# An early-fusion kernel on eight cores: one comparison per rank, ScalarE's square-root table, query weights centred later, and another order of the second layer

## The chip, the cores and the metric

The program runs on the eight NeuronCores of one Trainium2 chip, every core on two of sixteen images, with no exchange between cores. The time is the device time in microseconds of the slowest core. A core has TensorE (matmuls and transposes, results in eight PSUM banks), VectorE, ScalarE (activations by table), GpSimd and a queue on SyncE that issues the DMAs. In profile rows they are PE (its weight loads PEld), DVE, ACT, POOL and SPq.

## What is computed

```
h  = [tokens(Haar wavelet maps of the image, resized to 8x8) , txt]      # 192 x 64 per image
# layer 0
h  = h + softmax(xn xn^T / 8) xn          with xn = layernorm(h)
x  = layernorm(h);  w = x wr + br         # routing weight of each of 192 rows
sel = the 95 rows with the largest w (ties: the earlier row first)
h  = h + x + [row in sel] * w * (gelu(x w1 + b1) w2 + b2)
# layer 1
q,k,v = projections of layernorm(h): 16 query heads, one key/value head, RMS norm, rotary angles
a  = causal softmax(q k^T / 8) within a window of 128, times v
h  = h + a wo
h  = h + relu(expert(layernorm(h)))       # one of 32 experts, the router's largest
```

A core holds its two images as three tiles of 128 rows: tiles 0 and 1 are the first 128 rows of either image, tile 2 the last 64 of both. `ORDER = (0, 2, 1)` is the order in which the second layer takes them: where a function has an argument `n`, it means the n-th in this order, and `k` is a half of the sixteen heads.

## The kernel before

Nothing is scheduled by a program. Each engine's block ends in one list of calls written by hand, and this list is the engine's order; engines meet through counting semaphores only. An instruction that waits holds everything behind it on its engine. All loads are issued at the start on one queue: `pixels`, `first`, `txt`, `wqkv` (to `w_raw`), `route`, `ropes`, `masks`, `weights`.

*First layer.* TensorE turns pixels into tokens (`rows`, `columns`, `tokens`); VectorE norms them to `xa`; `first_transposed` and ScalarE give `xaT`; `first_scores`, `first_exponentials`, `first_contexts` are the attention; `attended` and `second_normed` give `xf`, and `second_transposed` with a copy gives `xfT`. `routes` multiplies the routing vector, repeated over 128 rows, so that each row of a bank holds all 192 weights of its image. `own_routes` picks each row's own weight (`wcol`), and `ranks` counts those before it. `first_hidden(n)`, `gelu(n)`, `first_bias` and `first_outputs(n)` are the dense part; `processed` joins both into `h` (tile `h0`).

*Query and key weights.* `centred(i)` multiplies `w_raw` by the centring matrix (a layernorm's mean taken into the weights), and `split_weights(i)` splits the product into a high and a low part in a rounded format (`w_hi`, `w_lo`), so that later matmuls run in that format without loss.

*Second layer.* `residual_transposed`, `residual_high`, `residual_low` make `xhl`; `queries(n, k)` and `keys_values(n)` fill the banks; `query_rope` (two VectorE products of 512 columns) and GpSimd's `rotate` turn them; `squares` sums each head's squares, by ScalarE with an accumulator for n = 0 and 1 (eight instructions of 64 columns) and by VectorE for n = 2; `query_roots`, `inverse_roots`, `scale` norm them. `keys_scaled` ends in `kk`. After transposes come high and low parts (`high`, `low`, `keys_high`, `keys_low`). `scores(n, u)` with `row_max(n, u)` find each row's maximum; `maxima_transposed`, `maxima` and a DMA put these as a row into `hot`; `exponents(n, e)` then computes scores anew, transposed, with the maximum subtracted; `probabilities`, `contexts(n, m)`, `contexts_transposed`, `projected(n)` follow.

*Last part.* `residual`, `normed`, `logits`, `picked`, `picks_transposed`, `hidden_inputs`, `hidden_picks`, `outputs` are the experts, for tiles 0 and 1 together and then tile 2. Argument `g` is 0 or 1.

`warm_...(n)` are n matmuls of `idle` data whose result nobody reads. A table load of ScalarE (ACT_TABLE_LOAD) stands where a function of another set follows; `load_set(f, n)` is a dummy activation that makes it happen at that place.

In the rows the helpers `mm` (L790) and `transposed` (L802), `copy` (L633) and `load_set` (L636) stand for all that they issue, so operations are told apart by tiles.

Of the kernel before, what the change touches and what calls it, by code (L numbers as in the profile page):

```python
# [5 lines left out]
ALU = mybir.AluOpType  # L6
# [15 lines left out]
NT = 3  # L22
# [9 lines left out]
FAR = 2.0 ** 100  # L32

# [30 lines left out]
DIVIDED_BY = ("dve", "dve", "dve", "dve", "dve", "dve", "dve", "dve", "dve")  # L64
C_HEADS = ((0, 6), (6, 11), (11, 16))
# [3 lines left out]
def early_fusion(nc, pixels, first, wqkv, route, ropes, masks, weights, txt, out):  # L69
    with ExitStack() as ctx:  # L70
# [10 lines left out]
        B_ROWS, B_COLS, B_TOK, B_XT1, B_S01, B_S2, B_CTX, B_XT2 = range(8)  # L81
        B_ROUTE, B_ROUTE2, B_H1, B_Y, B_CW = 0, 6, (2, 4), 5, (1, 3, 7)
# [3 lines left out]
        B_MT, B_C, B_X, B_WO = (7, 7, 2), (6, 7), (0, 1), (2, 3)  # L86
# [17 lines left out]
        idle, fold, side = sb("idle", [P, 512], BF16), sb("fold", [P, D]), sb("side", [P, 2])  # L104
# [7 lines left out]
        wcol, eq, rank, wsel = sb("wcol", [P, NT]), sb("eq", [P, NT, T]), sb("rank", [P, NT]), sb("wsel", [P, NT])  # L112
# [28 lines left out]
        up = signals("set_idle", "set_act", "set_pool", "set_side", "set_ones", "set_hot", "set_fold", "set_mask", "set_far", "set_one", "set_vone", "set_v", "cw_pe", "set_hi", "set_lo", "set_wqk",  # L141
# [3 lines left out]
                    "wcol_dve", "equal_dve", "rank_dve", "wsel_dve", "h1_pe", "h1_act", "y_pe", "hx_pool", "h_dve")  # L145
# [3 lines left out]
        q = signals("q_pe", "rope_dve", "rot_pool", "sq_act", "ssq_dve", "sdq_act", "rq_dve", "m_dve", "m_pool", "t_pe", "hi_act",  # L149
# [14 lines left out]
        def summed(n, k):  # L164

            if SUMMED_BY[n] == "act":
                return q["sq_act"], nth(n, k)
            return q["ssq_dve"], 2 * SUMMED_BY[:n].count("dve") + k + 1
# [50 lines left out]
        def _(sp):  # L219
# [22 lines left out]
        def _(gp):  # L242
# [70 lines left out]
            masks_rounded(), one_hots(), sums_of_inputs(), rotate(0, 0), rotate(0, 1), rotate(1, 0), values(), scale(1, 0)  # L313
            rotate(1, 1), diagonal_low(), rotate(2, 0), scale(2, 0), rotate(2, 1), diagonal_high(), repaired(0), far_rounded()
# [3 lines left out]
        def _(ve):  # L318
# [50 lines left out]
            def split_weights(i):  # L369

                src, cols = ((bank[B_CW[0]], slice(0, 512)), (bank[B_CW[2]][:, 0:128], slice(1024, 1152)),
                             (bank[B_CW[1]], slice(512, 1024)))[i]
# [3 lines left out]
                ve.tensor_tensor(w_lo[:, cols], src, w_hi[:, cols].bitcast(F32), ALU.subtract).then_inc(up["set_lo"], 1)  # L376

# [974 lines left out]
```

## Time and profile before

| | us |
|---|---|
| three timed runs | 93.06, 95.32, 91.16 (median 93.06) |
| profiled execution | 91.1 |
| its slowest core, first to last instruction | 89.3 |
| its eight cores | 86.4 to 89.3 |
| busy on the slowest core: TensorE, VectorE, ScalarE, GpSimd | 73.3, 53.1, 41.6, 19.7 |

The busy time of TensorE includes 82 warm-up matmuls. Shares of busy time are means over stages that differ; each stage has to be read by what ended its waits. The granted clock is TensorE's, as a share of 2.4 GHz.

### The profile page before, as it was taken

The numbers are of one execution on the slowest core, as the hardware profiler recorded it, in microseconds if no ns is written. First come the engines' busy times: TensorE is split into PE (matmuls) and PEld (weight loads), VectorE is DVE, ScalarE is ACT, GpSimd is POOL, SyncE is SP. The second block draws the span as 40 slices with busy tenths as digits, with TensorE's granted clock in tenths as the row PEclk, the third lists the DMA queues.
The fourth block names the chain that finished last, engine by engine and source line by source line (L and its number), as shares of the span: only waits on it lengthen the run. The fifth ranks groups of instructions, "written<-read, shape, count | busy, mean of one in ns | idle before, by whom it ended". The sixth has DMA issues, their size and how long they took to land.

```text
span 89.3 us, 2209 instructions; the slowest of 8 cores (86.4 to 89.3 us)
## 1 busy us (share of the span) xinstructions
PE 73.3 (82%) x863; PEld 56.0 (63%) x863; DVE 53.1 (59%) x169; ACT 41.6 (47%) x134; POOL 19.7 (22%) x33
## 2 busy tenths in 40 slices
PE   3999986998945009985999798789899997889990
PEld 2853772856634008764778577767689887576980
DVE  5139537587899998998885407573016219472631
ACT  6014971254879995723811343342840381515210
POOL 4000294200057305993940000020000000000000
PEclk9999999999999985899655559999999999999999
DMA  1889930000000000000000000000000000000001
GB/s 37 126 218 321 330 124 0 0 4 0 7 0 4 0 0 0 0 0 0 2 2 0 0 0 11 0 0 2 2 7 0 7 0 7 0 0 4 0 7 44
DMA packets 1578, 2.83 MB, mean 32 GB/s; under 512 B 592, under 2 KB 1248, under 8 KB 1568
## 3 DMA queue, kind: packets, MB, share of 16 engines
q1 hardware_dynamic: 1568, 2.69, 11.3%
q8 instruction: 7, 0.11, 0.5%
q14 instruction: 3, 0.02, 0.1%
HBM read 2.57 MB, written 0.10 MB: 30 GB/s over the span
## 4 chain that ended last, share of the span: by engine, by line
PE 54%; DVE 25%; ACT 11%; issue 5%; DMA 2%; SPq 1%; DVEq 0%; ACTq 0%
PE pair L790 45%; PE pair L802 8%; ACT p L744 5%; DVE qa L516 4%; DVE qb L516 2%; DVE negm L548 2%; DMA hot<-mT 2%; DVE on L561 2%; ACT L636 1%; ACT oT L633 1%; DVE sums L343 1%; DVE qa L532 1%; DVE xhl L453 1%; DVE h L397 1%; DVE ssq L522 1%
## 5 line engine op out<-in xcount | busy, mean ns | idle before, releaser
L790 PE MATMUL pair<-idle 128*128 128x256 bf16 x82 | 13.1, 301 | 1.5 <-DVE idle L319 1.5
L744 ACT ACTIVATE p<-pair 128x1024 f32<-128x1024 f32 (+1 forms) x7 | 6.3, 901 | 12.5 <-PE pair L790 12.5
L790 PEld LDWEIGHTS pair<-idle 128*128 128x128 bf16 x82 | 8.2, 108 | 3.6 <-DVE idle L319 1.5
L273 POOL TENSOR_TENSOR qa<-qa,qb 128x512 f32<-128x512 f32 x6 | 7.6, 1274 | 9.8 <-DVE qb L516 9.8
L548 DVE TENSOR_REDUCE negm<-pair 128x4 f32<-128x768 f32 (+2 forms) x8 | 7.6, 956 | 3.4 <-PE pair L790 3.4
L790 PE MATMUL pair<-vz,p 128*64 128x65 f32 x128 | 8.5, 226 | 0.5 <-DVE on L561 0.5
L790 PE MATMUL pair<-vx,p 128*64 128x65 f32 x128 | 8.6, 226 | 0.0
L790 PEld LDWEIGHTS pair<-vz,p 128*64 128x64 f32 x128 | 7.5, 141 | 1.4 <-issue 0.8
L554 DVE RECIPROCAL rec<-pair 128x5 f32<-128x5 f32 (+1 forms) x9 | 1.7, 189 | 10.9 <-PE pair L790 10.9
L790 PEld LDWEIGHTS pair<-vx,p 128*64 128x64 f32 x128 | 7.5, 140 | 0.4 <-issue 0.4
L723 ACT ACTIVATE sq<-pair 128x64 f32<-128x64 f32 x32 | 6.6, 237 | 0.5 <-DVE qb L516 0.4
L636 ACT ACT_TABLE_LOAD x5 | 6.4, 1283 | 0.8 <-PEq L1314 0.7
L633 ACT ACTIVATE oT<-pair 128x512 f32<-128x512 f32 x6 | 3.5, 599 | 6.6 <-PE pair L802 6.6
L723 ACT ACTIVATION_READ_ACCUMULATOR sq<-pair 128x1 f32 x32 | 6.5, 224 | 0.0
L790 PEld LDWEIGHTS pair<-kH,qH 64*128 64x128 f32 x48 | 4.2, 218 | 3.0 <-DVE negm L548 2.1
L790 PE MATMUL pair<-kH,qH 64*128 64x128 f32 (+2 forms) x48 | 5.1, 319 | 1.3 <-DVE negm L548 1.2
L802 PE MATMUL pair<-fst,qa 128*128 128x128 f32 x24 | 5.5, 382 | 0.0
L802 PE MATMUL pair<-fst,kk 128*128 128x128 f32 x3 | 0.9, 440 | 5.4 <-DVE kk L494 5.4
L802 PEld LDWEIGHTS pair<-fst,qa 128*128 128x128 f32 x24 | 4.2, 199 | 1.2 <-issue 0.9
L561 DVE TENSOR_TENSOR on<-pair,rec 128x320 f32<-128x320 f32 (+1 forms) x9 | 4.6, 514 | 0.3
L790 PE MATMUL pair<-w_hi,xhl 128*128 128x512 f32 (+1 forms) x9 | 3.6, 415 | 1.3 <-DVE xhl L453 1.3
L516 DVE TENSOR_TENSOR qa<-pair,rps 128x512 f32<-128x512 f32 x6 | 4.1, 683 | 0.0
(167 smaller groups left out, 160.4 us busy)
## 6 DMA issues: line engine op xcount, KB each, us to landing
wts<-weights SPq DMA_DIRECT2D x1, 960.0 KB, 8.7
rts<-route SPq DMA_DIRECT2D x1, 481.0 KB, 5.7
w_raw<-wqkv SPq DMA_DIRECT2D x1, 320.0 KB, 4.8
mk_raw<-masks SPq DMA_DIRECT2D x1, 224.0 KB, 6.7
rps<-ropes SPq DMA_DIRECT2D x1, 208.0 KB, 5.9
fst<-first SPq DMA_DIRECT2D x1, 132.0 KB, 2.3
h<-txt SPq DMA_DIRECT2D x1, 96.0 KB, 3.4
hot<-mT SPq DMA_DIRECT2D x6, 4.0 KB
```

The costliest lines, as they stand in the source:

```text
L273: gp.tensor_tensor(x, x, y[:, :, ::-1], ALU.add).then_inc(q["rot_pool"], 1)
L343: ins = ve.bn_stats(sums[:, n, t, :], src[:, t, :])
L516: ins = ve.tensor_tensor(dst[:, t, 8 * k:8 * k + 8, :].rearrange("q h (i c) -> q h i c", c=2), x, angle[:, t, :, :].unsqueeze(1).broadcast ...
L548: ve.tensor_reduce(negm[:, t, :, f, lo:lo + pairs], src, AX_X, ALU.max, negate=True).then_inc(c["s_dve"], 1)
L554: ve.reciprocal(rec[:, v, 0:src.shape[1]], src[:, :, D]).then_inc(c["rec_dve"], 1)
L561: ve.tensor_tensor(dst, src[:, :, 0:D], rec[:, v, 0:w].unsqueeze(2).broadcast_to([P, w, D]), ALU.mult).then_inc(c["o_dve"], 1)
L633: return ac.activation(dst, src, ACT.Copy)
L636: ac.activation(scrap[:, n:n + 1], zeros[:, 0:1], function)
L723: ins = ac.activation(sq[:, k, cols], src[:, cols], ACT.Square, accum_out=ssq[:, ORDER[n], 8 * k + h:8 * k + h + 1])
L744: ac.activation(dst, src, ACT.Exp).then_inc(c["e_act"], 1)
L790: return pe.matmul(dst, lhsT, rhs, start=start, stop=stop, skip_group_check=True)
L802: return pe.transpose(dst, src, ident)
```

## The change

1. **Ranks.** Before, `before` held 1 where the other row comes first and 0 elsewhere; three `is_equal` operations multiplied by it, and three `is_gt` operations added to them. Now `before` holds `LEVEL` = -2^-126 or 0, and one operation per tile asks whether `row - own` is greater than it. `routes`, `own_routes` and `ranks` are cut by tile, each tile in a bank of its own and with its own count.
2. **Weights.** `wqkv` comes as 128 rows of 768 columns (queries 0 to 511 with keys, values and the centring matrix in the upper 64 rows, queries 512 to 1023 with the same in the lower), not 64 rows of 1280. `keys_centred` stands behind the first transposes, both `centred` behind the first contexts, and both `split_weights` behind `second_normed`.
3. **ScalarE.** The three `residual_high` follow each other without a table load between them. The square root's table is loaded behind the first squares and `key_squares`; for the exponentials there is no `load_set` any more, so that the table loads directly ahead of the first `probabilities`. `squares(0, 0)`, `squares(1, 0)` and `key_squares` no longer wait for the ropes, which in turn wait for them.
4. **Second layer.** Another order on all four engines, below. The two DMAs per tile that write the maxima's rows are one, onto partitions 63 and 127.
5. **Warm-ups.** 61 in place of 82; `idle` is half as wide.

```diff
+LEVEL = -2.0 ** -126
+SQUARES_FIRST = ((0, 0), (1, 0),)
+ROPE_ORDER = ((1, 0), (1, 0), (0, 1))
+KEY_SQUARES_FIRST = True
...
-        w_raw, w_hi, w_lo = sb("w_raw", [D, 1280]), sb("w_hi", [P, 1152], F32R), sb("w_lo", [P, 1152], F32R)
+        w_raw, w_hi, w_lo = sb("w_raw", [P, 768]), sb("w_hi", [P, 1152], F32R), sb("w_lo", [P, 1152], F32R)
...
-                for g in range(2):
-                    row = 64 * g + 63
-                    sp.dma_start(hot[row:row + 1, ORDER[n], :, :, :].bitcast(F32).rearrange("o f h t -> o (f h t)"),
-                                 mT[8 * g:8 * g + 8, n, :].bitcast(F32)).then_inc(m_row[f"m_row{n}"], 16)
+                sp.dma_start(hot[63:P:64, ORDER[n], :, :, :].bitcast(F32).rearrange("o f h t -> o (f h t)"),
+                             mT[:, n, :].bitcast(F32)).then_inc(m_row[f"m_row{n}"], 16)
...
+            def ranks(t):
+                ve.wait_ge(a["wcol_dve"], t + 1)
+                ve.scalar_tensor_tensor(over[:, t, :], rows[t], wcol[:, t:t + 1], before[:, t // 2, :], ALU.subtract,
+                                        ALU.is_gt, accum_out=rank[:, t:t + 1]).then_inc(a["rank_dve"], 1)
...
             def key_rope():
                 ve.wait_ge(b["kv_pe"], NT)
+                if KEY_SQUARES_FIRST:
+                    ve.wait_ge(b["sqk_act"], 1)
...
             def squares(n, k):
                 src = bank[B_Q[n][k]]
-                ac.wait_ge(q["rope_dve"], nth(n, k))
+                ac.wait_ge(q["q_pe"], nth(n, k))
+                if (n, k) not in SQUARES_FIRST:
+                    ac.wait_ge(q["rope_dve"], roped(n, k))
...
             def centred(i):
+                h = slice(64 * i, 64 * i + 64)
...
-                mm(dst, w_raw[:, 1152:1280], w_raw[:, cols], True, True).then_inc(up["cw_pe"], 1)
+                mm(bank[B_CW[i]], w_raw[h, 640:768], w_raw[h, 0:512], True, True).then_inc(up["cw_pe"], 1)
+
+            def keys_centred():
+                pe.wait_ge(ld["ld_q"], 16)
+                mm(bank[B_CW[2]][:, 0:128], w_raw[0:D, 640:768], w_raw[0:D, 512:640], True, True).then_inc(up["cwk_pe"], 1)
...
-            load_set(ACT.Exp, 1), first_exponentials(0), first_exponentials(1), load_set(ACT.Sqrt, 0), deviation(1)
+            load_set(ACT.Exp, 1), first_exponentials(0), first_exponentials(1), load_set(ACT.Sqrt, 2), deviation(1)
...
-    c["before"] = (j < own).reshape(P, 2 * T)
+    c["before"] = np.where(j < own, LEVEL, 0.0).reshape(P, 2 * T)
```

TensorE, feed-forward part of the first layer; `xfT,rts` with 384 columns is `first_hidden`, the narrower ones are `routes`, `rts,h1T` is `first_outputs`. Before:

```order
L790 MATMUL pair<-idle 128x256 x7
L790 MATMUL pair<-xfT,rts 64x128 x2
L790 MATMUL pair<-xfT,rts 64x64 x2
L790 MATMUL pair<-xfT,rts 64x128 x2
L790 MATMUL pair<-xfT,rts 64x64 x2
L790 MATMUL pair<-xfT,rts 64x128 x2
L790 MATMUL pair<-xfT,rts 64x64 x2
L790 MATMUL pair<-xfT,rts 128x384
L790 MATMUL pair<-idle 128x256 x8
L790 MATMUL pair<-xfT,rts 128x384
L790 MATMUL pair<-rts,xfT 64x64 x6
L790 MATMUL pair<-rts,h1T 64x64 x12
```

and now:

```order
L820 MATMUL pair<-idle 128x256 x5
L820 MATMUL pair<-xfT,rts 128x384
L820 MATMUL pair<-xfT,rts 64x128 x2
L820 MATMUL pair<-xfT,rts 64x64 x2
L820 MATMUL pair<-xfT,rts 64x128 x2
L820 MATMUL pair<-xfT,rts 64x64 x2
L820 MATMUL pair<-xfT,rts 64x128 x2
L820 MATMUL pair<-xfT,rts 64x64 x2
L820 MATMUL pair<-xfT,rts 128x384
L820 MATMUL pair<-rts,xfT 64x64 x6
L820 MATMUL pair<-rts,h1T 64x64 x12
```

`first_hidden(0)` comes ahead of the routes, and the eight idle matmuls between the two hidden products are gone.

ScalarE, from the first layer's Gelu's end to the keys' high part; `sq` are the squares of the queries, `ksq` of the keys, `sd`, `sdk`, `sdq` the roots. Before:

```order
L633 ACTIVATE xhl<-pair 64x128
L636 ACT_TABLE_LOAD
L636 ACTIVATE scrap<-zeros 128x1
L633 ACTIVATE xhl<-pair 64x128 x2
L640 ACTIVATE sd<-mv,ln_eps 128x3
L723 ACTIVATE sq,ssq<-pair 128x64 x16
L688 ACTIVATE ksq<-pair 128x192
L701 ACTIVATE sdq<-ssq,eps_q 128x16
L723 ACTIVATE sq,ssq<-pair 128x64 x8
L694 ACTIVATE sdk<-ssk,eps_q 128x1 x3
L723 ACTIVATE sq,ssq<-pair 128x64 x8
L633 ACTIVATE kH<-pair 128x384
```

and now:

```order
L660 ACTIVATE xhl<-pair 64x128 x3
L754 ACTIVATE sq,ssq<-pair 128x64 x8
L717 ACTIVATE ksq<-pair 128x192
L667 ACT_TABLE_LOAD
L667 ACTIVATE sd<-mv,ln_eps 128x3
L754 ACTIVATE sq,ssq<-pair 128x64 x8
L723 ACTIVATE sdk<-ssk,eps_q 128x1 x3
L730 ACTIVATE sdq<-ssq,eps_q 128x16
L754 ACTIVATE sq,ssq<-pair 128x64 x8
L660 ACTIVATE kH<-pair 128x384
L754 ACTIVATE sq,ssq<-pair 128x64 x8
L660 ACTIVATE vz<-vs 64x3x64
```

The load stands behind the first eight squares, the keys' squares ahead of it, and the roots stand behind two blocks of eight squares, not behind two (the queries') and three (the keys').

VectorE, head of the second layer, from the queries' first rope to `kk`; `qa`, `qb` are a rope, `ka`, `kb` that of the keys. Before, the last rows of it:

```order
L407 TENSOR_SCALAR wqk<-rps 128x64
L409 TENSOR_TENSOR wqk<-wqk,rps 128x64
L481 TENSOR_TENSOR ka<-ka,kb 128x192
L527 RECIPROCAL rq<-sdq 128x16
L485 TENSOR_REDUCE ssk<-ksq 128x3
L516 TENSOR_TENSOR qa<-pair,rps 128x512
L516 TENSOR_TENSOR qb<-pair,rps 128x512
L489 RECIPROCAL rk<-sdk 128x3
L494 SCALAR_TENSOR_TENSOR kk<-ka,rk,wqk 128x128 x3
L532 TENSOR_TENSOR qa<-qa,rq 128x512
```

and now, from the last rope ahead of the keys:

```order
L542 TENSOR_TENSOR qa<-pair,rps 128x512
L542 TENSOR_TENSOR qb<-pair,rps 128x512
L486 RECIPROCAL rs<-sd 128x3
L509 TENSOR_REDUCE ssk<-ksq 128x3
L353 MEMSET vz 64x4 x2
L531 TENSOR_TENSOR vs<-pair,rs 128x192
L499 TENSOR_TENSOR ka<-pair,rps 128x192
L499 TENSOR_TENSOR kb<-pair,rps 128x192
L505 TENSOR_TENSOR ka<-ka,kb 128x192
L553 RECIPROCAL rq<-sdq 128x16
L513 RECIPROCAL rk<-sdk 128x3
L518 SCALAR_TENSOR_TENSOR kk<-ka,rk,wqk 128x128 x3
```

Two ropes that stood ahead of `kk` (`query_rope(1, 0)` and `(2, 0)`) now stand behind it, and `vs` ahead of it.

## Rows read from the trace of the kernel before

**Rows 1.** cores: span from first to last instruction, mean granted clock

```profile
core 0: 87.0 us, clock 0.961
...
core 4: 89.3 us, clock 0.924
```

**Rows 2.** busy us (instructions), granted clock, DMA share, GB/s: core 0, then core 4

```profile
33.50:43.00 9.50, 8.65 (x54) 6.73 (x56) 8.17 (x16) 4.47 (x13) 6.45 (x8) 0.68 0.00 0
...
43.00:53.00 10.00, 9.50 (x46) 6.95 (x44) 5.31 (x9) 3.67 (x6) 2.62 (x4) 0.51 0.00 1
```

**Rows 3.** chain of waits, core 4: start, us, what

```profile
53.42 0.64 SPq L233
...
54.10 1.77 DMA hot<-mT
...
63.88 6.21 PE pair L790 x140
```

**Rows 4.** timeline of TensorE, core 0, first layer: start, us, operation, waits

```profile
7.25 1.12 PE L790 MATMUL pair<-w_raw 64*128 64x512 f32 x2 [0.38 <-DMA w_raw<-wqkv]
...
16.70 2.07 PE L790 MATMUL pair<-xfT,rts 65*64 65x128 f32 x26
18.60 1.04 PE L790 MATMUL pair<-idle 128*128 128x256 bf16 x8
19.48 0.81 PE L790 MATMUL pair<-xfT,rts 65*128 65x384 f32 x2
...
20.78 1.04 PE L790 MATMUL pair<-rts,h1T 128*64 128x64 f32 x24
```

**Rows 5.** timeline of VectorE, core 0, first layer

```profile
7.73 0.54 DVE L356 TENSOR_SCALAR xa<-h,mv,rs 128x64 f32<-128x64 f32 x2
...
15.57 0.68 DVE L374 CAST w_hi<-pair 128x512 fp32r<-128x512 f32 x1
...
18.09 0.29 DVE L419 CUSTOM_DVE_ANT_0 diag<-pair,fst 128x128 f32<-128x128 f32 x1 [1.11 <-PE pair L790]
...
19.02 1.07 DVE L429 SCALAR_TENSOR_TENSOR eq<-pair,wcol,rts 128x192 f32<-128x192 f32 x3
...
21.26 0.16 DVE L438 SCALAR_TENSOR_TENSOR wsel<-rank,wcol 128x3 f32<-128x3 f32 x1
21.97 0.67 DVE L445 SCALAR_TENSOR_TENSOR h<-pair,wsel,hx 128x64 f32<-128x64 f32 x3 [0.55 <-PE pair L790]
```

**Rows 6.** timeline of VectorE, core 0, head of the second layer

```profile
26.04 0.69 DVE L516 TENSOR_TENSOR qa<-pair,rps 128x512 f32<-128x512 f32 x1
...
27.25 0.68 DVE L516 TENSOR_TENSOR qa<-pair,rps 128x512 f32<-128x512 f32 x1
...
32.63 0.88 DVE L494 SCALAR_TENSOR_TENSOR kk<-ka,rk,wqk 128x128 f32<-128x128 f32 x3
```

**Rows 7.** costliest groups, page: busy us, mean ns of one, idle before

```profile
L790 PE MATMUL pair<-idle 128*128 128x256 bf16 x82 | 13.1, 301 | 1.5 <-DVE idle L319 1.5
...
L723 ACT ACTIVATE sq<-pair 128x64 f32<-128x64 f32 x32 | 6.6, 237 | 0.5 <-DVE qb L516 0.4
```

**Rows 8.** timeline of ScalarE, core 0, before the first exponentials

```profile
43.98 1.28 ACT L636 ACT_TABLE_LOAD   x1
...
47.96 1.02 ACT L744 ACTIVATE p<-pair 128x1024 f32<-128x1024 f32 x1 [1.99 <-PE pair L790]
```

**Rows 9.** timeline of TensorE, core 0, second layer

```profile
33.56 0.90 PE L802 MATMUL pair<-fst,kk 128*128 128x128 f32 x3 [5.41 <-DVE kk L494]
...
38.54 1.11 PE L790 MATMUL pair<-kH,qH 64*128 64x128 f32 x8
...
46.72 0.50 PE L790 MATMUL pair<-qH,kH 64*128 64x512 f32 x2
...
53.70 0.50 PE L790 MATMUL pair<-qH,kH 64*128 64x512 f32 x2 [0.41 <-DMA hot<-mT]
```

**Rows 10.** timeline of VectorE, core 0, tail

```profile
76.24 0.30 DVE L594 MAX8 top<-pair 128x8 f32<-128x32 f32 x2 [1.61 <-PE pair L790]
```

More of the change, by code:

```diff
@@ L111, in early_fusion @@
         xf, xfT, hx = sb("xf", [P, NT, D]), sb("xfT", [D + 1, PT]), sb("hx", [P, NT, D])
-        wcol, eq, rank, wsel = sb("wcol", [P, NT]), sb("eq", [P, NT, T]), sb("rank", [P, NT]), sb("wsel", [P, NT])
+        wcol, over, rank, wsel = sb("wcol", [P, NT]), sb("over", [P, NT, T]), sb("rank", [P, NT]), sb("wsel", [P, NT])
         diag, h1T = sb("diag", [P, NT, P]), sb("h1T", [P, 2, PT])
@@ L620, in _ @@
-            deviation(), key_rope(), query_rope(1, 1), norm_weights(), keys_rotated(), inverse_roots(0), key_squares()
-            query_rope(2, 0), keys_scaled(), scale(0, 0), values(), scale(0, 1), inverse_roots(1), keys_low(), query_rope(2, 1)
-            query_squares(2, 0), low(0, 0), scale(1, 1), row_max(0, 0), query_squares(2, 1), row_max(0, 1), inverse_roots(2)
-            low(0, 1), row_max(1, 0), value_ones(), low(1, 0), row_max(1, 1), low(1, 1), scale(2, 1), row_max(1, 2), row_max(1, 3)
@@ new lines, in _ @@
+            split_key_weights(), attended(), second_normed(), split_weights(0), split_weights(1), own_routes(0), own_routes(1)
+            own_routes(2), ranks(0), ranks(1), ranks(2), selected(), processed(), residual_low(0), residual_low(1), norm_weights()
+            residual_low(2), moments(), query_rope(0, 1), query_rope(0, 0), query_rope(1, 1), deviation(), key_squares()
+            value_ones(), values(), key_rope(), keys_rotated(), inverse_roots(0), keys_scaled(), scale(0, 0), scale(0, 1)
@@ L1220, in _ @@
-            hidden_inputs(0, 0), logits(0), projected(2), picks_transposed(0), hidden_inputs(0, 1), hidden_inputs(0, 2)
-            hidden_inputs(0, 3), inputs_transposed(1), hidden_picks(0), warm_mid(1), logits(1), outputs(0, (0, 1))
+            warm_pixels(12), rows(), warm_tokens(2), columns(), warm_tokens(2), tokens(), warm_tokens(7), first_transposed(0)
+            first_transposed(1), keys_centred(), warm_first(5), first_scores(0), first_scores(1), first_contexts(), warm_first(2)
+            warm_first(7), centred(0), centred(1), second_transposed(), warm_first(5), first_hidden(0), routes(0), routes(1)
@@ new lines, in _ @@
+            routes(2), first_hidden(1), first_bias(), first_outputs(0), first_outputs(1), warm_route(1), residual_transposed(0)
+            residual_transposed(1), residual_transposed(2), queries(0, 0), keys_values(0), keys_values(1), queries(0, 1)
+            keys_values(2), queries(1, 0), queries(1, 1), keys_transposed(), queries(2, 0), queries_transposed(0, 0)
+            queries(2, 1), queries_transposed(0, 1), warm_exponents(1), warm_exponents(3), warm_exponents(2), scores(0, 0)
+            warm_exponents(7), scores(0, 1), queries_transposed(1, 0), maxima_transposed(0), warm_exponents(3), scores(1, 0)
@@ L1222, in _ @@
+            projected(1), contexts(2, 0), contexts(2, 1), contexts(2, 2), contexts_transposed(2, 0), inputs_transposed(0)
+            contexts_transposed(2, 1), logits(0), hidden_inputs(0, 0), projected(2), picks_transposed(0), hidden_inputs(0, 1)
+            hidden_inputs(0, 2), hidden_inputs(0, 3), inputs_transposed(1), hidden_picks(0), logits(1), outputs(0, (0, 1))
             hidden_inputs(1, 0), picks_transposed(1), hidden_inputs(1, 1), hidden_inputs(1, 2), hidden_inputs(1, 3)
```

203 lines of the change are left out of this document (101 added, 102 removed).

## The prediction

> **What bounds the kernel now.** I read the list of cores first. The slowest core, 4, spans 89.3 us, core 0 87.0 [rows 1]; the profiled execution took 91.1 us, so 1.8 us lie around the slowest span. The stretches say why core 4 is last: from 43 to 53 us its TensorE was granted 0.51 of full speed, that is the lower level, 1.2 GHz, nearly throughout; over the whole span its mean is 0.924 against core 0's 0.961 [rows 1, 2]. All working below is therefore on core 0. The three timed runs (91.16, 93.06, 95.32 us) have their median 1.96 us above the profiled execution.
>
> Next, the chain of waits and the timelines of each engine, stage by stage. In the first layer's feed-forward part the last wait is TensorE's: `h` starts at 21.97 us, while VectorE has had its ranks (`wsel`, 21.26 us, 0.16 long) ready for over half a microsecond [rows 4, 5]. In the head of the second layer VectorE is the bound: TensorE stood idle for 5.41 us until `kk` came [rows 9], and over the next stretch, 33.5 to 43 us, its granted clock was 0.68 [rows 2]. In the middle the maxima go ScalarE, DMA, TensorE (0.64 us of issue, then 1.77 us of DMA, ahead of the exponents) [rows 3]. From the last scores on TensorE bounds: 6.21 us of matmuls in one piece of the chain [rows 3].
>
> **First layer.** (a) `centred(0)` stood ahead of the first transposes and waited for the weights' DMA: it began at 7.25 us and took 1.12 [rows 4], so the transposes came at 8.37 though `xa` was complete at 8.27 and its first tile long before [rows 5]. Now a short `keys_centred` follows the transposes. I take 0.3 us earlier for `xaT`; bounds 0 and 0.5. The weights' tile grows from 320 to 384 KB, hidden behind the first moments. (b) The query weights are centred behind the first contexts, two 512-column products. Serial they are 2 x 1.12 = 2.2 us, or side by side (they use different halves of the rows) 1.1. Behind contexts and nine warm-ups that ends between 14.5 and 15.2 us, against `xf`, whose row-wise norms come at about 15 us: cost 0 to 0.3, taken as 0.
>
> The Trainium skill ("TensorE: Matmul & The Clock Gate", Part 3) says that matmuls in different row groups run concurrently; the exponents' first pair, on two halves of the rows, took 0.50 us together [rows 9], which fits it. By the skill the cost in (b) is 0, without it up to 0.3.
>
> (c) Their four VectorE splits of 0.7 us each (0.68 the cast [rows 5]) now stand together between `xf` and the routes: from about 15.3 us, 2.8 us long, to 18.1. Before, one pair stood there, and VectorE then idled until 18.09 [rows 5]. So they fill idle time, with no slack left. (d) The rank needs one comparison per tile: three `eq` operations, 1.07 us in a row [rows 5], are gone. Alone this is worth nothing, as TensorE was last. (e) It becomes worth something since TensorE's side shortens as well. `first_hidden(0)` stands ahead of the routes, so that Gelu's table load starts some 1.3 us earlier, and `warm_route(8)` is gone: from 18.60 to 19.48 us TensorE ran only warm-ups [rows 4]. Without them its own work is 1.90 (routes and one hidden, 16.70 to 18.60) + 1.30 (the other hidden and the bias, 19.48 to 20.78) + 1.04 (outputs [rows 4]) = 4.24 us, 0.88 less than now. Gelu (load 1.28 [rows 8], then 1.05 for both) ends before the outputs need it. VectorE's chain: 18.1 + 0.93 (own routes, 18.09 to 19.02) + 1.17 (three comparisons that add, with their reads: from the end of `eq`, 20.09, to 21.26 [rows 5]) + 0.16 = 20.36 us; TensorE's 16.4 (16.70 less the 0.3 of (a)) + 4.24 + 0.2 (its last result and VectorE's start) = 20.84. **Lead at `h`: 1.1 us** (bounds 0.6 and 1.5).
>
> **Second layer, head.** A query rope of one half tile costs 1.21 us (26.04 to 27.25 [rows 6]). Before, five of them stood ahead of `kk` (32.63 us); now three. That removes 2.42 us. Ahead of `kk` come instead `values` and `value_ones` (0.4 us), and a small wait before the first rope is gone. ScalarE's own side: the three high parts without a table load between them, then squares of one half tile (6.6 / 4 = 1.65 us [rows 7]), `key_squares`, the load (1.28 [rows 8]), `sd`, squares, roots: ready about 0.4 us before VectorE needs them. Lead at `kk`: 1.1 + 2.42 - 0.4 - 0.3 (ScalarE's roots, in case) = **2.8 us**.
>
> The ropes are not saved, only moved: one stands behind the scaled queries, ahead of `keys_low`, and two more ahead of `low(0,0)`. What is queued behind them: `keys_low`, for which `queries_transposed(0,1)` waits, and GpSimd's rotations, of which (2,1) and its scale are now last on GpSimd. There the slack is over 1 us by my walk. ScalarE is now the later one: `keys_high`, eight squares, the values' copies, roots and both high parts of query tile 0 come in a row, and `scores(0,0)` starts when these end, near 35.6 us. Before they started at 38.54 us, with TensorE at the lower level and behind seven warm-ups [rows 9]. Lead **2.9 us**. That TensorE's idle gap also moves ahead (24.7 to 30.6) lets the half-clock stretch end about when the scores start; if not, 0.5 to 1.0 us is lost.
>
> **Middle.** `exponents(0,0)` stands ahead of `scores(1,2)`, but the exponential's table load no longer runs in an idle stretch of ScalarE (43.98 us [rows 8]): it stands between `high(1,1)` and the first `p`. Walked forward, TensorE starts those exponents at 43.0 us (before 46.72 [rows 9]), ScalarE starts `p` at 44.8 (before 47.96 [rows 8]): lead **3.15 us**, of which the load took some 0.55. The skill ("ScalarE: Activation LUTs", What ACT_TABLE_LOAD costs) budgets about 2.7 us for a switch of table sets. This speaks against the move; by that figure the lead would be 1.7. The loads here take 1.28 us [rows 8], so I stay with 3.15.
>
> The two row DMAs become one with both partitions. The second of the pair was issued 0.64 us after the first [rows 3], so its landing comes up to 0.64 us sooner; if the merged one takes as long as both, 0. In exchange `scores(1,3)` and both last query transposes stand around it. `exponents(1,0)` started at 53.70 us, 0.41 after TensorE ran dry [rows 9]; now near 50.5: lead **3.2 us**. From here TensorE has the same work; only the order of contexts and exponents swaps, and `projected` ends 3.3 us earlier.
>
> **Tail.** `logits(0)` stands ahead of `hidden_inputs(0,0)`, and `xdT` is copied first. `top` at 76.24 us waited 1.61 us for TensorE [rows 10]; it gains 0.5, of which TensorE's own queue leaves 0.3; one warm-up less is 0.1. Lead 3.7.
>
> **Sum.** 1.1 (first layer) + 1.7 (to `kk`) + 0.1 + 0.25 + 0.05 + 0.1 + 0.4 = 3.7 us, less 0.1 for rounding waits in such a walk: 3.6. On the profiled execution: 91.1 - 3.6 = 87.5 us; on the median: 93.06 - 3.6 = 89.5. Which of them the next runs resemble nothing here shows, so the forecast is the middle, **88.5 us**.
>
> **Rivals.** *1. ScalarE takes over as the bound.* For: in the head it now starts squares before the ropes and has no gap from 22.9 us on; the table load has lost its cover. Against: what stands between the squares are short copies, and each is needed later than it is done in my walk. Price: the load in full, 1.28, and half of a block of squares, 0.8, so a lead of about 1.5: 89.6 to the profiled scale, 90.6 with the same middle. *2. The clock.* Twenty-one idle matmuls fewer keep TensorE busy (82 before [rows 7], 61 after). Core 4 paid 2.3 us for ten at the lower level [rows 1, 2]. If one core of eight spends the piece of 6.21 us [rows 3] at 1.2 GHz, it doubles: 6.2 us lost. The change is slower than before once a core loses more than 3.6 us so, that is over six tenths of this piece; slower by over 2% from 5.5 us on. A full loss gives 91.1 + 2.6 = 93.7. For: it did happen to one core; against: not to seven. *3. More than forecast.* Core 4's half-clock stretch doesn't come back (up to 2.3 us), and cores that waited longest for the weights lose that wait: 86 us. *4. The first layer doesn't move* since the splits delay the routes: VectorE at 18.1 has no slack. If the splits cost 0.9 us more, lead 2.7: 89.4.
>
> **How the numbers follow.** Forecast with rival 4, 0.62; rival 3, 0.14; rival 1, 0.16; clock, 0.08. The range runs from 86.0 (rival 3) to 91.5 (rival 1 by the median's scale) and leaves out most of the clock case. Within 2% (1.9 us) is about what a measurement here can't tell from no change. Faster by more: forecast, rivals 3 and 4, and a quarter of rival 1: 0.80; slower by more: 0.06; within: 0.14.
>
> **What would show it.** `h` should start near 20.9 us, with VectorE's `wsel` under half a microsecond earlier; `kk` near 29.8; the first scores near 35.6, released by ScalarE; the first `p` right behind a table load, near 44.8; mT's DMAs three in number, about 1.8 us each. Wrong would be: `p` or the scores later than their old times less 2 us, a wait of `routes` for VectorE, or a half-clock stretch over 50 to 68 us.

## Result: 87.3 us against 92.7, faster

The changed kernel took 87.28 us (median of four runs, 87.13 to 87.38), the kernel before 92.66 (91.16 to 95.32). The ratio is 0.952, with a 95% interval of 0.942 to 0.962; of the kernel before it uses only the two runs within 1.5% of its fastest, 91.16 and 92.26 us. The forecast was 88.5 us, range 86.0 to 91.5. The profiled execution took 87.32 us.

The list of cores, after. The columns are the span (first to last instruction) and the mean granted clock.

```profile
core 0: 85.3 us, clock 0.957
core 1: 83.1 us, clock 0.959
core 2: 82.4 us, clock 0.959
...
core 4: 82.9 us, clock 0.959
...
core 7: 85.5 us, clock 0.958
```

The eight cores fall into two groups: four span 82.4 to 83.1 us, four 85.3 to 85.5. In the other three runs it was the same with other cores, 11 long ones of 32 altogether and nothing between 83.3 and 85.3. No core has a mean clock as low as core 4's 0.924 in [rows 1]. So the time is that of a core of the upper group. I read a short core (2) for what the change does, and a long one (6) for what it costs.

TensorE of core 2, first layer to first contexts (start, us, operation, count, idle time before and its releaser), for [rows 4, 9]:

```profile
5.83 0.94 PE L820 MATMUL pair<-idle 128*128 128x256 bf16 x7
9.41 1.22 PE L820 MATMUL pair<-xaT 64*64 64x128 f32 x24
13.13 1.13 PE L820 MATMUL pair<-w_raw 64*128 64x512 f32 x4
16.16 2.91 PE L820 MATMUL pair<-xfT,rts 65*128 65x384 f32 x28
19.40 0.97 PE L820 MATMUL pair<-rts,h1T 128*64 128x64 f32 x24
...
30.36 0.90 PE L832 MATMUL pair<-fst,kk 128*128 128x128 f32 x3 [5.72 <-DVE kk L518]
35.54 0.66 PE L820 MATMUL pair<-kH,qH 64*128 64x128 f32 x8
42.42 0.50 PE L820 MATMUL pair<-qH,kH 64*128 64x512 f32 x2
45.02 0.47 PE L820 MATMUL pair<-kH,qH 64*128 64x192 f32 x4 [1.06 <-DVE negm L574]
49.48 0.42 PE L820 MATMUL pair<-qH,kH 64*128 64x512 f32 x2
```

VectorE of core 2, for [rows 5, 6, 10]:

```profile
15.15 0.68 DVE L390 CAST w_hi<-pair 128x512 fp32r<-128x512 f32 x1
17.79 0.28 DVE L442 CUSTOM_DVE_ANT_0 diag<-pair,fst 128x128 f32<-128x128 f32 x1
19.46 0.41 DVE L455 SCALAR_TENSOR_TENSOR over<-pair,wcol,rts 128x192 f32<-128x192 f32 x1
19.92 0.16 DVE L460 SCALAR_TENSOR_TENSOR wsel<-rank,wcol 128x3 f32<-128x3 f32 x1
20.53 0.67 DVE L467 SCALAR_TENSOR_TENSOR h<-pair,wsel,hx 128x64 f32<-128x64 f32 x3 [0.45 <-PE pair L820]
29.43 0.88 DVE L518 SCALAR_TENSOR_TENSOR kk<-ka,rk,wqk 128x128 f32<-128x128 f32 x3
...
71.40 0.30 DVE L620 MAX8 top<-pair 128x8 f32<-128x32 f32 x2 [1.18 <-PE pair L820]
```

ScalarE of core 2, for [rows 8]:

```profile
42.99 1.28 ACT L775 ACT_TABLE_LOAD   x1
44.29 1.02 ACT L775 ACTIVATE p<-pair 128x1024 f32<-128x1024 f32 x1
```

Against core 0 before, the lead grows along the kernel: 1.4 us at `h` (21.97 to 20.53), 3.2 at `kk` (32.63 to 29.43), 3.0 at the first scores (38.54 to 35.54), 4.3 at the first exponents (46.72 to 42.42), 3.7 at `p`, which now stands right behind its table load (47.96 to 44.29), 4.2 at the exponents of the second tile (53.70 to 49.48), 4.8 at `top`, and 4.6 at the end (spans 87.0 and 82.4).

Now the same matmuls on core 6, a long one:

```profile
10.78 2.18 PE L820 MATMUL pair<-xaT 64*64 64x128 f32 x24
14.98 2.10 PE L820 MATMUL pair<-idle 128*128 128x256 bf16 x9
17.01 1.32 PE L820 MATMUL pair<-w_raw 64*128 64x512 f32 x4
18.62 0.71 PE L820 MATMUL pair<-idle 128*128 128x256 bf16 x5
```

The 24 scores take 2.18 us in place of 1.22; an idle matmul takes 0.23 us, and from 18.62 on 0.14. Every core begins at the lower rate: the first twelve idle matmuls take 2.74 us, 0.23 each, on core 2 as on core 6. Core 2 left it near 4.5 us, core 6 only while the centring ran, at 17 us. Below, this moment is called the rise. `h` started at 23.72 us on core 6, 3.2 later than on core 2. Behind that both run alike: `kk`, scores, exponents and `p` are each 3.2 us later (32.63, 38.73, 45.61 and 47.48). The granted clock does not show it:

```profile
10.00:13.00 3.00, 2.96 (x28) 2.30 (x26) 0.29 (x1) 1.46 (x3) 0.00 (x0) 1.00 0.65 236
```

That row is core 6 from 10 to 13 us (busy time and instructions of TensorE, its weight loads, VectorE, ScalarE, GpSimd; granted clock; DMA share; GB/s). The clock column reads 1.00 where every matmul takes its double time. The Trainium skill ("TensorE: Matmul & The Clock Gate", Part 1, Seeing it yourself) warns that the recorded clock events can be unreliable. The durations bear that out here: 1.00 was recorded where the matmuls took double their time.

### The profile page after: what moved, and what is told of

Same layout as the page of the kernel before. It is cut to its first block, busy times and chain, and to the rows that moved or that the text cites. A ratio compares the mean times of both kernels' runs of the same rounds, so it can differ in the third digit from the quotient of the medians.

```text
span 85.5 us, 2161 instructions; the slowest of 8 cores (82.4 to 85.5 us)
## 1 busy us (share of the span) xinstructions
PE 71.2 (83%) x842; PEld 53.4 (62%) x842; DVE 51.4 (60%) x166; ACT 41.3 (48%) x132; POOL 19.2 (22%) x33
## 4 chain that ended last, share of the span: by engine, by line
PE 65%; DVE 17%; ACT 11%; issue 4%; DVEq 0%; ACTq 0%
PE pair L820 58%; PE pair L832 6%; ACT sq L754 5%; DVE negm L574 5%; ACT p L775 2%; DVE on L587 2%; DVE qa L542 2%; DVE qb L542 1%; DVE qa L558 1%; DVE xa L373 1%; ACT sdk L723 1%; DVE kL L524 1%; DVE xd L610 1%; ACT L667 1%; DVE sums L597 0%
## 5 line engine op out<-in xcount | busy, mean ns | idle before, releaser
L820 PE MATMUL pair<-idle 128*128 128x256 bf16 x61 | 12.6, 361 | 1.2 <-DVE idle L336 1.2
L820 PEld LDWEIGHTS pair<-idle 128*128 128x128 bf16 x61 | 6.9, 125 | 3.8 <-DVE idle L336 1.2
L820 PE MATMUL pair<-kH,qH 64*128 64x128 f32 (+2 forms) x48 | 4.4, 285 | 2.3 <-DVE negm L574 2.0
L820 PEld LDWEIGHTS pair<-kH,qH 64*128 64x128 f32 x48 | 3.5, 186 | 3.7 <-DVE negm L574 2.7
L660 ACT ACTIVATE qH<-pair 128x512 fp32r<-128x512 f32 x6 | 3.3, 581 | 2.8 <-PE pair L832 2.8
L832 PE MATMUL pair<-fst,qa 128*128 128x128 f32 x24 | 4.5, 328 | 0.0
L832 PEld LDWEIGHTS pair<-fst,kk 128*128 128x128 f32 x3 | 0.5, 213 | 6.2 <-DVE kk L518 6.2
L280 POOL TENSOR_TENSOR hx<-h,xf 128x192 f32<-128x192 f32 x1 | 0.6, 592 | 16.7 <-DVE xf L373 16.7
```

The costliest lines, as they stand in the source:

```text
L660: return ac.activation(dst, src, ACT.Copy)
L820: return pe.matmul(dst, lhsT, rhs, start=start, stop=stop, skip_group_check=True)
L832: return pe.transpose(dst, src, ident)
```

## Experiments

Of a run's eight cores, those with neither an early nor a late stretch of long matmuls are its short cores; their span tells what an edit does to the chain, and the count of the others what it does to the clock. The runs fall into three series, each on a chip of its own (e1 to e4, e5 to e8, e9 to e12); the kernel before, measured beside each, had medians of 93.8, 92.6 and 92.35 us. The changed kernel was not measured again beside them.

### Where the long cores come from: e1 to e4

My theory was that the changed start lets cores miss the rise of the clock.

**e1**

```diff
-        idle, fold, side = sb("idle", [P, 256], BF16), ...
+        idle, fold, side = sb("idle", [P, 512], BF16), ...
...
-            warm_pixels(12), rows(), warm_tokens(2), columns(), warm_tokens(2), tokens(), ...
+            warm_pixels(10), rows(), warm_tokens(3), columns(), warm_tokens(3), tokens(), ...
```

> The changed kernel with the start as before the change: the idle tile 512 wide, and 10, 3 and 3 warm-ups around rows and columns (it has 12, 2 and 2 with a tile of 256 columns). Theory: the long cores of the changed kernel (85.3 to 85.5 us beside 82.4 to 83.1) are long because their matmuls stay at double length until about 17 us, and the changed warm-ups let that happen. Then no core is long here, all span 82.5 to 83.6 us, and the time is 84.6 to 85.4. Rival: the long cores come from something else in the first layer (the centring moved out of the wait for the weights, or a difference between cores): then one to five cores still span 85.3 to 85.8 and the time stays at 87.1 to 87.6.

87.49 us (87.36 to 87.69); 7 of 32 cores long, 85.6 to 85.9. The theory missed: with the old start, long cores stay. Whether seven of 32 is fewer than eleven, so few cores do not tell.

**e2**: `warm_pixels(12), ..., warm_tokens(3), ..., warm_tokens(3)`, idle tile 256 wide.

> The changed kernel with 12, 3 and 3 warm-ups in place of 12, 2 and 2, the idle tile 256 wide as in it. If what matters is how much TensorE does between rows, columns and tokens, no core is long: spans 82.5 to 83.8, time 84.7 to 85.6. If what matters is when the first warm-up starts (1.20 us now, 1.47 before), one to five cores stay long and the time is 87.1 to 87.7.

86.56 us: two runs without a long core at 85.48 and 85.55, two with one and two of them at 87.56 and 87.62. Three of 32, fewer, but not none.

**e3**

```diff
-        idle, fold, side = sb("idle", [P, 512], BF16), ...
+        idle, fold, side = sb("idle", [P, 256], BF16), ...
...
-            warm_pixels(10), rows(), warm_tokens(3), columns(), warm_tokens(3), tokens(), ...
+            warm_pixels(12), rows(), warm_tokens(2), columns(), warm_tokens(2), tokens(), ...
```

> The kernel before with only the start of the changed kernel: idle tile 256 wide, 12, 2 and 2 warm-ups. Theory: some cores then keep matmuls of double length in the first layer, and their span is 2 to 3 us longer than the others'; the time is 1 to 3 us over the kernel before, 93.5 to 95.5. Rival (the start is not the cause): no core shows it, and the time is that of the kernel before within 1%.

93.81 us, ratio 0.997 (0.983 to 1.010): no difference. But the trace has long cores in this old kernel too. TensorE of its core 2, span 90.2 us:

```profile
7.62 2.07 PE L790 MATMUL pair<-w_raw 64*128 64x512 f32 x2
...
11.88 2.19 PE L790 MATMUL pair<-xaT 64*64 64x128 f32 x24
```

The 27 runs of the kernel before itself have them too. In 74 of their 216 cores the mean clock shows a late stretch (0.945 or less), which can hide an early one. Of the other 142, by span and mean clock alone (90 us and more at 0.961 or above, as this core has), 22 are such, and 9 of 54 in e3. The profile of before happened to show none. So the early stretch is old. In the changed kernel it is more frequent, 11 of 32, and with the same start it was 11 of 32 in e7, 12 of 32 in e8, and 12 of the 28 cores of e5 without a late stretch. In the kernel before it was easily missed: 26 of the 27 runs also have a core held up late.

**e4**: `warm_pixels(8), ..., warm_tokens(3), ..., warm_tokens(3)`.

> The changed kernel with 8, 3 and 3 warm-ups: four fewer ahead of rows, one more in the two places behind. The pixels land before these warm-ups end, so rows can start up to 0.7 us sooner. If the warm-ups ahead of rows are what brings the short matmuls, more cores are long than in the changed kernel and the time is 86.5 to 87.5; if those between rows and tokens are, no core is long and the time is 84.2 to 85.2.

86.87 us (86.79 to 87.09); 9 of 32 long, at 84.8 to 85.3. The time fits the first alternative, but no more cores are long than in the changed kernel, so it doesn't decide between them. Against e2, which differs only in twelve warm-ups ahead of the pixels' product instead of eight, it is 9 long cores to 3: those ahead may matter too, but the counts are too small to show it.

### What brings a late core up: e6 to e8

**e6**

```diff
-            warm_pixels(12), rows(), warm_tokens(2), columns(), warm_tokens(2), tokens(), warm_tokens(7), first_transposed(0)
+            warm_pixels(12), rows(), warm_tokens(3), columns(), warm_tokens(3), tokens(), warm_tokens(11), first_transposed(0)
```

> The changed kernel with 12, 3, 3 and 11 warm-ups (it has 12, 2, 2 and 7): one more each behind rows and columns, four more ahead of the first transposes, where cores with short matmuls wait 0.65 us for xa anyway. Theory: a core is long when its matmuls have not become short by the end of these seven warm-ups, since what follows is small matmuls. More of them give the late cores their chance: no core is long in any run, spans 82.4 to 84.3, time 84.8 to 86.0. Rival: long cores do not depend on them; one to four per run span 85.5 to 86.5, time 87.3 to 88.3.

86.32 us (85.20 to 86.42, five runs). 34 of 40 cores span 82.2 to 83.8, the other six 84.4 to 84.6; none reaches 85. The expected 86.0 is missed by 0.3 us, since those six still lose 2 us. The profiled run had none (82.3 to 83.4 us). What they are is shown by e10 below, which has the same start. TensorE of its core 0, which spans 84.8 us where the shortest of that run spans 83.0:

```profile
6.66 2.53 PE L825 MATMUL pair<-idle 128*128 128x256 bf16 x11
...
10.39 0.72 PE L825 MATMUL pair<-idle 128*128 128x256 bf16 x5
```

The eleven still take 0.23 us each, the five behind them 0.14. So this core, too, missed the rise near 6 us, but it came up near 10 us and not near 17, and loses about 2 us in place of 3. That is what the added warm-ups bring. That they make late cores rarer is not shown: without a late stretch and at least 1.8 us over the shortest are 6 of 40 cores here, but 7, 9 and 7 of 32 in e9, e10 and e11.

Its short cores are as short as those of the changed kernel: the added warm-ups fit into the 0.65 us for which TensorE waited there.

**e7**

```diff
-            ... keys_centred(), warm_first(5), first_scores(0), first_scores(1), first_contexts(), ...
+            ... keys_centred(), warm_first(9), first_scores(0), first_scores(1), warm_first(4), first_contexts(), ...
```

> The changed kernel with its start unchanged, but nine warm-ups instead of five ahead of the first scores and four ahead of the first contexts, where the kernel before has four. If a core that missed the rise at about 6 us gets it here, its matmuls become short from about 11 us and its span is 84 to 85, so that the time is 86 to 86.8. If not, long cores span 85.6 to 86.6 and the time is 87.5 to 88.5.

88.69 us (88.36 to 89.04); 11 of 32 cores long, now at 86.5 to 87.2. The nine warm-ups take 2.10 us on core 1, at the lower rate to the last, and so do the four:

```profile
9.61 2.10 PE L820 MATMUL pair<-idle 128*128 128x256 bf16 x9
11.64 2.18 PE L820 MATMUL pair<-xaT 64*64 64x128 f32 x24
13.75 1.04 PE L820 MATMUL pair<-idle 128*128 128x256 bf16 x4
16.22 1.39 PE L820 MATMUL pair<-idle 128*128 128x256 bf16 x9
```

A core that missed the rise near 6 us doesn't get it here; the warm-ups only make it later, 88.69 us where the second alternative had 87.5 to 88.5. On this core the rise comes within the nine idle matmuls at 16.22 us (1.39 us in place of 2.10), ahead of the centring's products.

**e8**

```diff
-            ... warm_tokens(7), first_transposed(0)
+            ... warm_tokens(7), centred(0), first_transposed(0)
...
-            warm_first(7), centred(0), centred(1), second_transposed(), ...
+            warm_first(7), centred(1), second_transposed(), ...
```

> The changed kernel with one of the two 512-column products of the centring put back where the kernel before has it, between the tokens' warm-ups and the first transposes (it waits there for the weights' DMA, landing at 7 to 8.5 us). Theory: in the kernel before this product, or the wait at it, was what brought the late cores to short matmuls. Then no core is long, but h is 0.3 to 1.5 us later by the wait: spans 82.8 to 84.6, time 85.3 to 86.5. Rival: long cores stay, 85.5 to 87 us, time 87.5 to 89.

94.83 us (94.75 to 95.18), slower than the kernel before. Both theories missed. 12 of 32 cores span 92.9 to 93.4 us, one 87.7, the rest 82.4 to 83.8. Core 0:

```profile
8.28 2.07 PE L820 MATMUL pair<-w_raw 64*128 64x512 f32 x2 [0.38 <-DMA w_raw<-wqkv]
...
19.20 2.07 PE L820 MATMUL pair<-w_raw 64*128 64x512 f32 x2
...
35.82 0.63 PE L820 MATMUL pair<-w_hi,xhl 128*128 128x512 f32 x1
...
45.09 0.82 PE L820 MATMUL pair<-idle 128*128 128x256 bf16 x6
```

Its matmuls stay at the double length through the whole first layer and all queries, until about 45 us; it lost 10 us by the first scores (46.57 against 36.49 us on core 1). The row of its granted clock:

```profile
20.00:30.00 10.00, 10.00 (x74) 6.14 (x72) 5.26 (x21) 2.93 (x4) 4.11 (x4) 1.00 0.00 1
```

TensorE was busy for 10.00 of these 10 us, and did not come up. The product placed there doesn't help a late core. Nor is it the wait at it that holds the core down: cores 4 and 7 did not wait (their product stands right behind the warm-ups, at 7.87 and 7.83 us) and span 93.0 us all the same. In core 6 of the changed kernel the rise came while the two products ran side by side at 17 us; here one runs alone at 19.20 and none comes. But the pair is not needed for a rise. Core 0 of the changed kernel, also a long one, came up in the idle matmuls ahead of it:

```profile
14.99 1.88 PE L820 MATMUL pair<-idle 128*128 128x256 bf16 x9
16.80 1.13 PE L820 MATMUL pair<-w_raw 64*128 64x512 f32 x4
```

Why e8's cores stay down until 45 us is open.

### Late stretches at 1.2 GHz: e5 and e12

**e5** puts the second layer back: orders of all engines from `residual_transposed` on with their warm-ups, waits and banks, two row DMAs, `load_set(ACT.Exp, 1)`, ropes ahead of squares.

```diff
-SQUARES_FIRST = ((0, 0), (1, 0),)
-ROPE_ORDER = ((1, 0), (1, 0), (0, 1))
-KEY_SQUARES_FIRST = True
+SQUARES_FIRST = ()
+ROPE_ORDER = ((0, 1), (0, 1), (0, 1))
+KEY_SQUARES_FIRST = False
...
-            value_ones(), values(), key_rope(), keys_rotated(), inverse_roots(0), keys_scaled(), scale(0, 0), scale(0, 1)
...
+            deviation(), key_rope(), query_rope(1, 1), norm_weights(), keys_rotated(), inverse_roots(0), key_squares()
...
```

> The changed kernel with its second layer put back as before: orders of all five engines from the first query products on, two row DMAs, the exponential's table load behind the first maxima, ropes ahead of squares. Only the first layer's part of the change is left. My sum gave the first layer 1.1 us and the trace of the changed kernel shows 1.4 (h at 20.53 us beside 21.97). So cores whose clock is never lowered late should span 84.9 to 86.1 us (86.3 to 87.6 in the kernel before). Two views differ on the slowest core. If the late stretches at the lower clock level, which cost the kernel before another 1 to 7 us on some core in each run, come from the second layer's old order, they stay, and the time is 90.5 to 93. If they went with the first layer's changes, the mean granted clock is 0.955 to 0.962 on all cores and the time is 87.5 to 89.8.

90.47 us (90.32 to 93.00); shortest core 84.7. TensorE of its core 3:

```profile
36.47 0.66 PE L821 MATMUL pair<-kH,qH 64*128 64x128 f32 x8
...
44.51 0.50 PE L821 MATMUL pair<-qH,kH 64*128 64x512 f32 x2
```

So the first layer is worth 1.4 us on a short core (86.1 to 84.7, the shortest of all runs each), as at `h`, and the second another 2.5 (84.7 to 82.2): about 0.9 by the first scores, and 2.1 by the first exponents. The late stretches are back with the old order: core 1 (mean clock 0.939) was granted 0.51, 0.50 and 0.50 from 42 to 48 us, and in one run a core spanned 91.1 at 0.869. So the old second layer is enough to bring them, if less often than in the kernel before: 4 of 32 cores here, 18 of 56 in the runs of before beside it. The time lies at the lower edge of what this alternative had (90.5), and not for its reason. In three of the four runs (90.32 to 90.61) the slowest core is one with the early stretch, 88.5 to 88.8 us.

**e12** (from here on e6 is the base)

```diff
-            warm_exponents(7), scores(0, 1), queries_transposed(1, 0), maxima_transposed(0), warm_exponents(3), scores(1, 0)
-            queries_transposed(1, 1), scores(1, 1), warm_exponents(2), exponents(0, 0), scores(1, 2), scores(1, 3)
+            scores(0, 1), queries_transposed(1, 0), maxima_transposed(0), scores(1, 0)
+            queries_transposed(1, 1), scores(1, 1), exponents(0, 0), scores(1, 2), scores(1, 3)
```

> The base without the twelve warm-ups between the first scores and the first exponents (7, 3 and 2). In the kernel before, and in the one with its second layer, some cores had a second stretch at the lower clock level from 42 to 53 us; in the changed kernel none had one. If TensorE's sparser work between the first scores and the first exponents is what brings that stretch, some cores show a granted clock of 0.5 somewhere in 38 to 50 us, mean clock 0.92 to 0.94 and 1.5 to 4 us more: time 87.5 to 90.5. If the new order of scores, exponents and transposes keeps TensorE up by itself, all cores stay at 0.955 to 0.962 and the shortest are within 0.3 us of 82.3, time 86.0 to 86.6.

90.21 us (89.69 to 91.16), and every core of every run has a mean clock of 0.883 to 0.919. Cores 1 and 3, and 43 to 46 and 49 to 52 us of core 3:

```profile
core 1: 84.1 us, clock 0.919
...
core 3: 88.3 us, clock 0.884
```

```profile
43.00:46.00 3.00, 3.00 (x18) 2.21 (x18) 2.48 (x5) 1.95 (x3) 1.80 (x4) 0.50 0.00 0
...
49.00:52.00 3.00, 3.00 (x11) 2.41 (x12) 1.43 (x2) 0.81 (x3) 0.00 (x0) 0.50 0.00 0
```

Here the granted clock does show the level, 1.2 GHz. The first alternative came true on every core, and stronger than it was put. The twelve idle matmuls between the first scores and the first exponents, taken out together, are worth 3.4 to 3.9 us (89.69 and 90.21 against e6's 86.32, another series). The new order alone does not keep TensorE up.

### The terms of the sum: e9 to e11

**e9**

```diff
-            routes(2), first_hidden(1), ...
+            routes(2), warm_route(8), first_hidden(1), ...
```

> From here on the base is the variant with 12, 3, 3 and 11 warm-ups (shortest cores 82.2 to 82.5 us, median 86.3 us). This one puts warm_route(8) back between the routes and the second hidden product of the first layer. My prediction priced its removal at 0.88 us on TensorE's chain to h, which TensorE still ends last. Expected by it: h of a short core near 21.3 instead of 20.5, shortest cores 83.0 to 83.3 us, the time 87.0 to 87.4. Rival: VectorE's chain (wsel ends at 20.08) is the real end and hides half of it: h at 20.9, shortest cores 82.6 to 82.8.

86.85 us, 0.15 under the range; shortest core 83.0, within its own. VectorE of core 4:

```profile
19.77 0.16 DVE L460 SCALAR_TENSOR_TENSOR wsel<-rank,wcol 128x3 f32<-128x3 f32 x1
21.16 0.67 DVE L467 SCALAR_TENSOR_TENSOR h<-pair,wsel,hx 128x64 f32<-128x64 f32 x3 [1.23 <-PE pair L820]
```

From `wsel` to `h` it is 1.39 us instead of 0.61, so the eight warm-ups cost 0.78 (priced at 0.88).

**e10**

```diff
-                ve.scalar_tensor_tensor(over[:, t, :], rows[t], wcol[:, t:t + 1], before[:, t // 2, :], ALU.subtract,
-                                        ALU.is_gt, accum_out=rank[:, t:t + 1])
+                ve.scalar_tensor_tensor(over[:, t, :], rows[t], wcol[:, t:t + 1], before[:, t // 2, :], ALU.is_equal, ALU.mult)
...
+                ve.scalar_tensor_tensor(over[:, t, :], rows[t], wcol[:, t:t + 1], over[:, t, :], ALU.is_gt, ALU.add,
+                                        accum_out=rank[:, t:t + 1])
```

> The base with the ranks as before the change: an equality operation and a comparison per tile instead of one comparison. The prediction says that the single comparison is worth nothing alone and something only with TensorE's side shortened. Now that it is, three operations of 0.36 us each go on VectorE's chain, which has 0.45 us of slack at h: h 0.6 to 0.7 us later (21.1 to 21.2), shortest cores 82.8 to 83.1 us, time 86.8 to 87.1. Rival: TensorE still hides it, h at 20.5 to 20.7 and the shortest cores within 0.2 us of 82.3.

86.82 us, shortest core 82.9. Core 7:

```profile
17.65 0.28 DVE L442 CUSTOM_DVE_ANT_0 diag<-pair,fst 128x128 f32<-128x128 f32 x1
20.88 0.16 DVE L465 SCALAR_TENSOR_TENSOR wsel<-rank,wcol 128x3 f32<-128x3 f32 x1
21.07 0.67 DVE L472 SCALAR_TENSOR_TENSOR h<-pair,wsel,hx 128x64 f32<-128x64 f32 x3
```

`wsel` is 1.10 us later behind `diag` (3.23 instead of 2.13), `h` 0.68 (3.42 instead of 2.74): the idle time of 0.45 is used up, and `h` waits for nothing but VectorE. The one comparison is worth 0.7 us beside the shorter TensorE chain. That it is worth nothing beside the longer one is read from [rows 5], where TensorE ended last by 0.55 us; it was not run.

**e11**

```diff
-SQUARES_FIRST = ((0, 0), (1, 0),)
+SQUARES_FIRST = ((0, 0),)
-            ... query_rope(1, 1), deviation(), key_squares()
+            ... query_rope(1, 1), query_rope(1, 0), deviation(), key_squares()
...
-            query_rope(1, 0), keys_low(), ...
+            keys_low(), ...
```

> The base with one of the two ropes put back ahead of the keys on VectorE (query tile 1 of the order, half 0; its squares then follow it, as before the change). The prediction priced each at 1.21 us on kk. If VectorE's chain alone bounds the head, kk and the first scores come 1.2 us later (36.7 instead of 35.5) and the shortest cores span 83.3 to 83.6 us, time 87.3 to 87.7. If ScalarE's squares are the bound there (the first scores were released by ScalarE), part of it is hidden: 0.2 to 0.8 us, shortest cores 82.5 to 83.1.

87.07 us, 0.2 under the first alternative's range; shortest core 83.4, within it. VectorE, then TensorE of core 3:

```profile
20.33 0.67 DVE L467 SCALAR_TENSOR_TENSOR h<-pair,wsel,hx 128x64 f32<-128x64 f32 x3 [0.45 <-PE pair L820]
...
30.43 0.88 DVE L518 SCALAR_TENSOR_TENSOR kk<-ka,rk,wqk 128x128 f32<-128x128 f32 x3
```

```profile
36.56 0.66 PE L820 MATMUL pair<-kH,qH 64*128 64x128 f32 x8 [0.68 <-ACT qH L660]
```

`kk` is 10.10 us behind `h` instead of 8.90, and its first scores (36.56 us) 16.23 instead of 15.01. One rope costs 1.2 us in full. TensorE waits 0.68 us for ScalarE ahead of these scores, yet ScalarE hides none of the rope: from `kk` to the scores it is 6.13 us here and 6.11 in the changed kernel, as ScalarE's own last work (`keys_high` and the high parts behind it) hangs on `kk` too: in the changed kernel it idles 0.95 us until the keys' transposes come.

## Why the prediction was right, and where it was not

**First layer, right, somewhat under.** `h` was foreseen at 20.84 us and came at 20.53; `wsel` ended 0.45 us earlier and TensorE was last, as said. The splits stand without a gap ahead of `diag` (15.15 to 17.79; foreseen 15.3 to 18.1). The two centring products took 1.13 us together [rows 4: one took 1.12], so they ran side by side and (b) cost nothing. e9 and e10 show steps (d) and (e) as a pair. So rival 4, a first layer that does not move, did not happen.

**To `kk`, right, under by 0.4.** Foreseen near 29.8, was 29.43; most of that is the first layer's 0.3. e11 confirms 1.2 us for a rope.

**First scores, right** (35.6; 35.54). In the traces of e9, e10 and e11 TensorE waits 0.42, 0.39 and 0.68 us for ScalarE there, as foreseen; in the changed kernel's core 2 its last six warm-ups end at that moment, since they ran partly at the lower level (1.13 us, in e9 0.82). Rival 1 did not happen: ScalarE ends last, but at the time that the walk had for it.

**Middle, the mis-sized term.** From the first scores to the exponents of the second tile I gave 0.3 us (lead 2.9 to 3.2), and it was 1.2 (3.0 to 4.2). First scores to first exponents took 8.18 us before [rows 9] and 6.88 now; e5, with the first layer new and the second old, has 8.04. So 1.2 to 1.3 us come from the second layer's new order in this stretch, where I priced 0.8 (43.0 us for the exponents, which came at 42.42). e5 puts all of it back at once, so how it divides over scores, transposes and maxima is not shown. My second loss, of 0.5 us towards the exponents of the second tile, did not come: TensorE came to them without a wait, so the DMA was not on the path. The table load stood on the path, as I wrote: it started the moment `high(1,1)` ended and `p` followed it, 44.29 where I had 44.8. It cost 0.6 us of the lead (4.3 to 3.7), where I had about 0.55. The Trainium skill ("ScalarE: Activation LUTs", What ACT_TABLE_LOAD costs) makes up its figure of about 2.7 us from 1.28 for the load and 1.38 for a drain. The trace agrees on the load, 1.28 us; of a drain it shows nothing, neither ahead of the load nor behind it, where `p` starts after 0.02 us. By the full figure, an estimate, the lead at `p` would have been 2.3 us instead of 3.7. What two DMAs instead of one would cost I did not try by itself.

**The end of a short core**: 4.6 us against core 0, 3.9 between the shortest cores of all runs of both kernels (86.1 and 82.2). The sum said 3.6.

**The clock was the wrong place of a right worry.** I looked for a stretch at 1.2 GHz over 50 to 68 us, with a chance of 0.08. None came in 32 cores, by their mean clocks of 0.957 to 0.960. What came is an early stretch, until 17 us, that costs 3 us on a third of all cores and so in each of the four runs; the profile of before, which I read, had none. Against it the first half of rival 3 came true: a late stretch like core 4's is gone, on all cores. In numbers, on the profiled executions: 91.1, less 2.3 for core 4's late stretch, less 4.6 for the chain, plus 3.1 for the early stretch is 87.3. On that scale my sum gave 87.5, and that it came so close is luck: the chain's term was 1.0 us too small, and the two terms of the clock, which stood in no sum, together cost 0.8. Without the early stretch the time would be near 85.3, as two runs of e2 and one of e6 measured, and outside my range.

**Still open**: what decides whether a core comes up between 4 and 7 us, near 10, or not until 17, when all run the same instructions at the same times until then. The runs show that the moment differs from core to core and from run to run, that one more idle matmul in two places lost fewer cores (e2, 3 of 32 against 11), that four more ahead of the first transposes bring late cores up near 10 us (e10), and that those placed later don't (e7). Why the early stretch is more frequent, 11 of 32 against 22 of 142, is open as well: neither the start (e1) nor the centring's place (e8) undid it, and that e5 keeps it with the old second layer points to the first layer's part of the change.

e6 is the best version: 86.32 us beside 87.28, with a range that lies below the changed kernel's, though not measured side by side with it.

## What to carry to other kernels

A chain shortened on one engine pays only up to the next engine's end: cost the pair, as with the ranks and `warm_route`. Warm-up matmuls are worth nothing or several microseconds by their place: those between the first scores and exponents are worth 3.4 to 3.9 us (e12), those between routes and hidden product cost 0.8 (e9), and eight more around the first layer's scores brought no late core up and made it 1.0 to 1.7 us later (e7). With eight cores the time is the slowest one's, so read all cores' spans over several runs before a single profile, and take the shortest ones for the chain and the count of the long ones for the clock.

## What the runs showed of the hardware

TensorE's matmuls can stay at double length until 45 us although it is busy for all of a stretch of 10 us, and the granted clock reads 1.00 all that time (e8); in these traces only a fall from the upper level shows in that record (0.50 in e12). Durations of one form of instruction, here the idle matmul's 0.23 us against 0.12 to 0.14, are the safer reading. Whether a core is caught differs between cores that execute the same instructions at the same times.
